# First feed-forward layer of an eight-core Trainium2 kernel: the order of its token tiles, and where the first four come from

### What does this kernel compute?

```python
x = x + attn_a(layernorm(x), mix_k, mix_v, mix_r, Wk, Wv, Wr, Wo, time_decay, time_first)   # recurrence over tokens
x = x + ffn(layernorm(x), w1, b1, w2, b2)
x = x + attn_b(layernorm(x), Wq, bq, Wk, bk, Wv, bv, Wo, bo, proj)                          # causal over tokens
x = x + ffn(layernorm(x), w1, b1, w2, b2)

def ffn(x, w1, b1, w2, b2):            # every token by itself
    h = gelu(bitlinear(x, w1, b1))     # 1024 -> 4096
    return bitlinear(h, w2, b2)        # 4096 -> 1024

def bitlinear(x, w, b):                # ternary weights, 8-bit activations
    xn = x * rsqrt(mean(x * x) + 1e-6)
    return quant8(xn) @ ternary(w).T + b
```

### What does the change do?

In the first feed-forward layer the tiles are taken in the order 12, 13, 14, 15, 0, 1, ..., 11 (`ffn_tile`); in the second it stays 0 to 15. Its first four tiles are read in `xs(0)` to `xs(3)`, where the first attention has left them: the statistics wait on the count of VectorE's residual additions (`v_res`) in place of a load. The four stores of tiles 12 to 15 to r1 on GpSimd's queue, and the four loads of tiles 0 to 3 on SyncE's queue with their waits for those stores, are gone; tiles 0 to 3 are now loaded where tiles 4 to 7 were.

```diff
+    def ffn_tile(n):
+        return (n + 12) % 16 if n < 16 else n - 16
...
@@ attn_a_dma
-            if gg == 7:
-                for k in range(2):
-                    e.wait_ge(S["d_r%d" % k], 48)
-                    e.dma_start(out=xs(k), in_=r1v[:, k, :]).then_inc(S["d_xl%d" % k], 16)
             for i in halves[8:] if gg > 3 else halves:
                 load_half(e, i)
@@ ffn_stream
             if n >= 4:
                 e.wait_ge(S["v_m2"], k - 3)
-                e.dma_start(out=dst[:, n - 4, :], in_=xs(n)).then_inc(S["d_xs%d" % (n % 4)], 16)
+                e.dma_start(out=dst[:, ffn_tile(k - 4), :], in_=xs(n)).then_inc(S["d_xs%d" % (n % 4)], 16)
                 e.wait_ge(S["d_xs%d" % (n % 4)], 16 * (k // 4 - f))
-            if n in (2, 3) and f == 0:
-                e.wait_ge(S["d_r%d" % n], 48)
-            if n >= 4 or n >= 2 and f == 0:
-                e.dma_start(out=xs(n), in_=src[:, n, :]).then_inc(S["d_xl%d" % (n % 4)], 16)
+                e.dma_start(out=xs(n), in_=src[:, ffn_tile(k), :]).then_inc(S["d_xl%d" % (n % 4)], 16)
         for n in range(12, 16):
             e.wait_ge(S["v_m2"], 16 * f + n + 1)
-            e.dma_start(out=dst[:, n, :], in_=xs(n)).then_inc(S["d_xs%d" % (n % 4)], 16)
+            e.dma_start(out=dst[:, ffn_tile(16 * f + n), :], in_=xs(n)).then_inc(S["d_xs%d" % (n % 4)], 16)
@@ attn_a_gpsimd
-                for t in (2 * gg - 2, 2 * gg - 1):
+                for t in (2 * gg - 2, 2 * gg - 1) if gg < 7 else ():
                     store(t)
...
         x_roots(e, 0, 0)
-        store(14)
-        store(15)
@@ x_stats
-        e.wait_ge(S["d_xl%d" % (n % 4)], 16 * (n // 4 + 1))
+        if n < 4:
+            e.wait_ge(S["v_res"], 26 + 2 * n)
+        else:
+            e.wait_ge(S["d_xl%d" % (n % 4)], 16 * (n // 4))
```

### Where does the old version spend its time?

The page is one execution under the profiler, slowest core; times in us unless marked ns, Lnnn a source line. Parts: engine busy times, 40 slices in busy tenths (PEclk is TensorE's granted clock), DMA queues, the critical chain, the costliest instruction groups (busy, mean ns, idle before and its releaser), DMA issues.

```text
span 1857.2 us, 31343 instructions; the slowest of 8 cores (1844.8 to 1857.2 us)
## 1 busy us (share of the span) xinstructions
PE 1615.2 (87%) x11006; PEld 932.7 (50%) x11044; DVE 1196.8 (64%) x2119; ACT 1005.4 (54%) x1360; POOL 233.0 (13%) x248
## 2 busy tenths in 40 slices
PE   2587877774899999999988879888979999999998
PEld 1365655542444544454456656655634445454544
DVE  3376778766767676777734544455667676767773
ACT  3486877764545555454536555555535455454543
POOL 1001000000222111111101101011111121111110
PEclk9698988876999999999998999999989999999999
DMA  9997475555158101010130111111310101010100
GB/s 177 263 300 229 146 212 175 181 193 171 58 93 157 46 24 46 24 47 34 35 105 1 69 69 69 69 57 48 127 57 24 46 24 46 24 46 24 46 23 24
DMA packets 59144, 167.52 MB, mean 90 GB/s; under 512 B 5984, under 2 KB 6240, under 8 KB 58992
## 3 DMA queue, kind: packets, MB, share of 16 engines
q1 hardware_dynamic: 46640, 134.59, 21.7%
q0 software_dynamic: 12352, 30.94, 8.0%
HBM read 149.25 MB, written 33.55 MB: 98 GB/s over the span
## 4 chain that ended last, share of the span: by engine, by line
PE 65%; DVE 14%; DMA 8%; issue 7%; ACT 3%; SPq 2%; POOL 1%; DVEq 1%; ACTq 0%; POOLq 0%
PE pb L664 24%; PE pb L651 22%; PE pb L719 3%; DMA xt<-r_hbm 2%; DMA warena<-wv_t 2%; DMA w<-w_t 2%; PE pbf L760 2%; DVE sa L1319 2%; PE pbf L640 2%; DMA r_hbm<-xt 1%; PE pb L760 1%; PE pb L640 1%; PE pb L778 1%; PE pb L553 1%; PE pbf L778 1%
## 5 line engine op out<-in xcount | busy, mean ns | idle before, releaser
L651 PE MATMUL pb<-w,xqT 128*128 128x512 fp8e4 x2048 | 471.0, 381 | 7.4 <-DVE hbuf L1476 4.4
L664 PE MATMUL pb<-w,hqT 128*128 128x512 fp8e4 x2048 | 452.0, 379 | 0.0
L664 PEld LDWEIGHTS pb<-w,hqT 128*128 128x128 bf16 x2048 | 199.0, 98 | 234.4
L651 PEld LDWEIGHTS pb<-w,xqT 128*128 128x128 bf16 x2048 | 196.0, 98 | 223.3 <-issue 12.7
L1060 ACT ACTIVATE hbuf<-hbuf 128x1024 f32<-128x1024 f32 x128 | 134.6, 1052 | 143.7 <-DVE hbuf L1476 139.8
L1054 ACT ACTIVATE hqT<-pb,cst 128x1024 bf16<-128x1024 f16 x64 | 71.2, 1113 | 174.5 <-PE pb L640 174.5
L1065 ACT ACTIVATE sqjunk<-hbuf 128x1024 bf16<-128x1024 f32 x128 | 135.0, 1054 | 9.1 <-ACT hbuf L1060 0.4
L1476 DVE SCALAR_TENSOR_TENSOR hbuf<-pb,warena 128x512 f32<-128x512 f32 x128 | 94.0, 747 | 65.2 <-PE pb L651 62.3
L1476 DVE SCALAR_TENSOR_TENSOR hbuf<-pb,fx,b1r 128x512 f32<-128x512 f32 x128 | 94.0, 747 | 64.0 <-PE pb L651 61.3
L719 PE MATMUL pb<-xnT,warena 128*128 128x256 bf16 x1024 | 125.1, 284 | 5.2 <-ACT kT L1120 4.3
L719 PEld LDWEIGHTS pb<-xnT,warena 128*128 128x128 bf16 x1024 | 102.6, 102 | 22.1 <-issue 6.5
(11 more groups left out here) (245 smaller groups left out, 2502.8 us busy)
## 6 DMA issues: line engine op xcount, KB each, us to landing
w<-w_t SPq DMA_DIRECT2D x32, 1024.0 KB, 15.5
xt<-r_hbm SPq DMA_DIRECT2D x57, 512.0 KB, 4.1
w<-w_t SPq DMA_DIRECT2D x34, 512.0 KB, 7.4
r_hbm<-xt SPq DMA_DIRECT2D x25, 512.0 KB, 2.6
stage<-w_t SPq DMA_DIRECT2D x22, 512.0 KB, 6.4
y<-xt SPq DMA_DIRECT2D x16, 512.0 KB, 2.9
r_hbm<-xt POOLq DMA_DIRECT2D x12, 512.0 KB, 5.4
xt<-x POOLq DMA_DIRECT2D x8, 512.0 KB, 9.6
```

The costliest lines, as they stand in the source:

```text
L651: m = e.matmul(pb[cb % 4][:], xqT[:, 128 * ic:128 * ic + 128], W8[:, 4096 * cb + 512 * ic:4096 * cb + 512 * ic + 512], start=(ic == 0), st ...
L664: m = e.matmul(pb[4 + oh][:], hqT[:, 128 * hc:128 * hc + 128], W8[:, o:o + 512], start=(hc == 0), stop=(hc == 31))
```

### What were the times without the change?

| what | value |
|---|---|
| time, median of 3 runs | 1864.37 us (1863.32 to 1901.4) |
| profiled execution: time / span of its slowest core | 1858.34 us / 1857.2 us |
| spans of the eight cores in it | 1844.8 to 1857.2 us |
| busy: PE / DVE / ACT / POOL | 1615.2 / 1196.8 / 1005.4 / 233.0 us (87 / 64 / 54 / 13%) |
| chain that ended last, by engine | PE 65%, DVE 14%, DMA 8%, issue 7%, ACT 3%, SPq 2% |
| chain, line `DMA xt<-r_hbm` / `DMA r_hbm<-xt` | 2% / 1% |
| PE busy and granted clock, 440 to 480 us | 24.07 of 40 us, 0.77 |
| PE busy and granted clock, 500 to 520 us | 20.00 of 20 us, 1.00 |

### What happened to the run time?

Faster: a run takes 0.53% less time than it did.

| | before | after |
|---|---|---|
| time, median | 1864.95 us (lowest 1863.32) | 1854.31 us (lowest 1853.21) |
| ratio, 95% interval | | 0.9947 [0.9935, 0.9960] |
| profiled execution: time / span of its slowest core | 1858.34 / 1857.2 us | 1856.89 / 1855.9 us |
| chain that ended last: DVE / DMA / PE | 14 / 8 / 65% | 12 / 9 / 66% |
| bytes moved by DMA on that core | 167.52 MB | 163.33 MB |

The ratio is a gain of 9.9 us, between 7.5 and 12.1 us. The medians take in some executions with one die at a lower clock, the ratios do not.

A forecast was written before the change was run, and what follows sets the result against it. The prediction took the kernel to be bound at the attention to feed-forward seam by the first tile's load. From 1864.4 us it took 7.2 to 8.3 us, giving about 1856.5 us, range 1849 to 1864 us.

The forecast's parts named there:

- The kernel hangs on one transfer at the seam: Between first attention and first feed-forward layer, the first tile's 10.50 us load keeps VectorE standing 8.28 us before its statistics.
- VectorE takes its program in order, so the recurrence behind the statistics waits as well: At the seam, the recurrence's numerators start only at 443.29 us; TensorE, needing them for its last gate product, stands 7.22 us.
- What VectorE does next waits for nothing that comes late, so its whole sequence moves forward: After the first statistics, VectorE's sequence moves forward by 8.28 us at most, 7.22 us where TensorE's idle time is saved.
- The other three loads are worth nothing: Loads of feed-forward tiles two to four delay nothing: second statistics follow the last residual by 0.17 us, later ones land during TensorE work.
- 7.2 to 8.3 us: Whole kernel: the total time forecast to be saved from 1864.4 us, giving about 1856.5 us, 0.4% faster.
- The way to the other side: At the seam, VectorE or ScalarE wait instead for weight halves or bias; gain given back, 1866 us; no separate chance given.

### Why was the prediction right?

The main cause of the measured gain is one wait. VectorE stood on average 9.28 us (7.93 to 10.81 us by core) before the statistics of the first feed-forward tile, because tile 12 had to be stored and the first tile loaded into its buffer, and the last gates of the attention stood behind it in VectorE's program; the change leaves 0.17 us of it. With the store and load of tile 12 alone put back, 6.80 us of the wait came back, and 7.5 of the 9.5 us gained in the mean span of the eight cores went. The time fell from 1864.95 to 1854.31 us, ratio 0.9947 [0.9935, 0.9960], and in the repeat beside the experiments the ratio was 0.9952 [0.9940, 0.9965].

- **"The kernel hangs on one transfer at the seam": right.** With tile 12 alone sent through DRAM again the wait was back (6.80 us on average), and the ratio to before was 0.9990 [0.9968, 1.0012]: little of the gain was left. With the tiles 13 to 15 sent through DRAM and tile 12 kept, the gain stayed: 0.9961 [0.9948, 0.9974]. The mean span of the eight cores, which scatters less than the slowest core's time, fell by 9.5 us (8.2 to 10.8) with the change, by 2.0 us (0.1 to 4.0) with tile 12 sent through DRAM, and by 9.9 us (8.0 to 11.8) with the other three.
- **"VectorE takes its program in order, so the recurrence behind the statistics waits as well": right.** In the kernel before, with all its traffic, the numerators of the recurrence, a ternary step of the weights and a gate were moved ahead of the statistics. The wait shrank from 9.28 to 2.75 us on average, and the time by 5.0 us (3.2 to 6.7). More than half of the gain came without a byte less moved. The Trainium skill, "PSUM — Partial Sum Buffer", section "Engine vs sequencer instructions", calls the queues of ScalarE, VectorE and GpSimd strict FIFO; the trace agrees, since work that needed nothing of the load, the numerators, started 1.88 us after the statistics did and not in the 8.28 us before them.
- **"What VectorE does next waits for nothing that comes late, so its whole sequence moves forward": right.** From the first statistics to the last gate VectorE took 16.13 us before and 16.14 us after, averaged over the eight cores.
- **"The other three loads are worth nothing": right.** The second tile's statistics follow the last residual of the attention by 0.17 us in every trace, with the loads and without. The three may count a little in another way, as company in the queues: with tile 12 alone sent through DRAM its wait was 2.48 us shorter than before, and its load took 9.01 us in place of 11.19 us. That the other three transfers are the cause is argued, not shown. It matters only as long as tile 12 goes through DRAM.
- **"7.2 to 8.3 us": right in kind, a little small against the measured 9.9 us (7.5 to 12.1).** The wait was sized from one core, the slowest of one execution, which stood 8.28 us; the eight stood 9.28 us on average, and in the five executions after the change the slowest core was not always the same one. The lower bound, TensorE's idle 7.22 us before its last gate product, did not bind: the chain went through VectorE. From VectorE's clearing of the statistics' buffer to TensorE's first hidden product (the tile's input times the layer's first weights) the eight cores gained 8.72 us on average, so 9.11 us less at the statistics (9.42 to 0.31 us from the clearing) arrived there nearly whole.
- **The way to the other side, that weight halves or the bias come no sooner and take the gain back: it did not happen.** On the slowest core SyncE issued the weight halves 15.59 us after the clearing before and 7.49 us after it now, so they moved with VectorE, and no wait for them or for the bias arose ahead of the first hidden product.

What remains open is small. In the averages of single traces, 8.72 us are gained at the first hidden product, 7.91 us at the last one of this layer, and only 6.12 us at the last instruction, as if something late in the kernel took 2 us back. More executions speak against it: over 17 of the kernel before and 6 of the changed one the mean span of the eight cores fell by 9.5 us (8.2 to 10.8), from 1854.5 to 1845.0 us. So the smaller number is most likely the spread between single executions. That the order of the tiles, 12 first, is worth anything of its own was not tried by itself; the kernel with this order and tile 12 through DRAM gained 2.0 us in the mean span (0.1 to 4.0), no more than its shorter wait accounts for (2.26 us at the first hidden product).

### What carries over to other kernels?

Where a stage ends with a tile in a buffer and the next one begins with a load into that buffer, look at what the load holds up: begin the next stage with the tile that is already there, or at least put the instruction that waits behind all work that doesn't need it. Here only the load that VectorE's in-order program stood on was worth removing; three more tiles kept out of DRAM added nothing that could be measured. Size such a wait over all cores rather than on the slowest one of one profile, and where the metric is the slowest core, look at the mean span of all cores as well: it scatters less.

### What did the runs show of the hardware that was not expected?

**A load of 512 KB that took 10.50 us in one place.** The chain of the kernel before has its first feed-forward load with that length, where the median from issue to landing of all 57 loads of this kind is 4.1 us. Six weight halves of 512 KB had been issued in the 7 us before it, and the windows of that trace show the DMA engines busy throughout while it was under way; that this is why it was slow is a reading, not tested (columns: window, its length, then busy us of PE, PEld, DVE, ACT and POOL, granted TensorE clock, DMA share, GB/s).

```profile
430.00:433.13 3.13, 0.76 (x4) 0.58 (x5) 0.80 (x2) 2.63 (x3) 0.00 (x0) 0.50 1.01 411
433.13:441.41 8.28, 3.77 (x18) 2.03 (x15) 0.00 (x1) 4.02 (x5) 0.00 (x0) 0.50 0.96 332
```

The Trainium skill, "DMA: Bandwidth & Descriptors", section "Anatomy of one DMA — SWDGE (gpsimd) path", gives a fixed 2.0 us and the bytes at 436 GB/s; an estimate by it is 3.2 us for this transfer. That fit is for another issuing path and has no term for other transfers under way; the measured 10.50 us decide.

**The same products took up to 1.5 us longer at a lower granted clock.** The output products behind the last gate ran slower on the slowest core of the changed kernel than on that of the kernel before: of the two halves of the first tile, 3.07 and 1.89 us became 3.57 and 2.56 us, and from the last gate to the first hidden product 9.42 us became 10.16 us. The rows of before:

```profile
457.54 0.69 DVE L1341 SCALAR_TENSOR_TENSOR gT<-th,pn 128x512 bf16<-128x512 bf16 x1 [0.18 <-DVE pn L1335]
...
458.87 3.07 PE L553 MATMUL pb<-warena,gT 128*128 128x512 bf16 x7 [3.36 <-DVE gT L1341]
...
461.77 1.89 PE L553 MATMUL pbf<-warena,gT 128*128 128x512 bf16 x8
```

And of after:

```profile
452.57 0.69 DVE L1337 SCALAR_TENSOR_TENSOR gT<-th,pn 128x512 bf16<-128x512 bf16 x1 [0.18 <-DVE pn L1331]
...
453.51 3.57 PE L549 MATMUL pb<-warena,gT 128*128 128x512 bf16 x8 [2.97 <-DVE gT L1337]
...
456.88 2.56 PE L549 MATMUL pbf<-warena,gT 128*128 128x512 bf16 x8
```

The first half has 7 records before and 8 after, so its two times are not quite of the same work. From the first weight load of these products to the first hidden product, the granted clock was 0.81 before and 0.74 after (same columns as above, first the row of before, then that of after):

```profile
458.46:466.96 8.50, 8.09 (x32) 3.52 (x34) 5.75 (x7) 3.75 (x4) 0.57 (x1) 0.81 0.62 227
453.48:462.73 9.25, 9.22 (x33) 3.75 (x33) 5.75 (x7) 3.76 (x4) 0.00 (x0) 0.74 0.48 173
```

Such a mean mixes two levels, 1.2 and 2.4 GHz. In both kernels TensorE had stood some 3 us waiting for the last gate (3.36 and 2.97 us) and then ran without a stop; the lower mean after says that less of that work ran at the upper level. On this core it took back 0.74 us of the 8.11 us gained at the statistics.

That the change brought this about is not shown, since the cores of one kernel differ as much. From the last gate to the first hidden product the eight cores took 9.26 to 10.22 us before (9.76 us on average), 9.35 to 10.78 us after (10.14 us), and 9.26 to 10.53 us in the second trace of the changed kernel (10.00 us). The shortest of before went with a granted clock of 0.83 over the products, the longest of after with 0.70.
